# Expert blocks of 256 tokens beside the last attention tiles, set-up spread over the first tiles

## What was changed

Blocks hold 256 tokens, so there are 35 of them. The two stages share one step function on each engine: block `j` is handled at steps `64 + 9 + j` and after, beside what is left of attention. The first 12 blocks are scheduled from the counts after 52 tiles (`early`), and their rows are read before tiles 52 to 63 are sent; the other 23 are scheduled by `late`. All 4 hidden chunks of a block lie in two PSUM banks. A scatter no longer waits for the one before. The constants that the first tiles don't need, and the products of weights, move to steps 2 to 6; the pads of `qkp` and `vb` are copied by ScalarE. Many pieces of attention move by one step or to another place in their step.

```diff
-SKEW = 14
-BLOCK = 512
+START = 64
+EARLY = 12
+EARLY_TILES = 52
+BLOCK = 256
...
-            for t in range(TILES, TILES + SKEW):
+            for t in range(TILES, 112):
                 step(t, t % UNROLL, t // UNROLL)
...
-            sp.dma_start(cst[:], consts).then_inc(cst_loaded, 16)
-            for i in range(2):
-                sp.dma_start(qkp[i][:], consts[:, qlo:qhi]).then_inc(pads_loaded, 16)
-            for i in range(8):
-                sp.dma_start(vb[i][:], consts[:, vlo:vhi]).then_inc(pads_loaded, 16)
+            sp.dma_start(cst[:, 0:CFIRST], consts[:, 0:CFIRST]).then_inc(cst_loaded, 16)
...
+                if at(t, START + 14):          # and at START + 10, + 12 for rows 8 to 11, 4 to 7
+                    sp.wait_ge(S.early_done, 2)
+                    for n in range(2):
+                        sp.wait_ge(routed[n], 64 * ((EARLY_TILES // 4 + 1 - n) // 2))
+                    for j in range(0, 4):
...
+                j = t - START - 11             # TensorE: rows to experts and back
+                if block(t, j):
+                    after_block(pe, S.gA_done, j)
+                    for fc in range(FC):
+                        if fc == 2:
+                            after_block(pe, S.gB_done, j)
+                        m = mm(bC[:, 0:BLOCK], wr[j % 4][:, FF + fc * E:FF + (fc + 1) * E], gl[j % 2][:, fc, :], start=(fc == 0), stop=(fc == FC - 1))
+                j = t - START - 9
+                if block(t, j):
+                    for q in range(BK):
+                        m = tr(bA[:, q * P:(q + 1) * P], xr[j % 12][:, q, 0:E], K.ident)
+                j = t - START - 10
+                if block(t, j):
+                    for fc in (2, 3):
+                        m = mm(bS[:, fc * BLOCK:(fc + 1) * BLOCK], wr[j % 4][:, fc * P:(fc + 1) * P], xrT[j % 2][:], start=True, stop=True)
+                j = t - START - 9
+                if block(t, j):
+                    for fc in (0, 1):
+                        m = mm(bS[:, fc * BLOCK:(fc + 1) * BLOCK], wr[j % 4][:, fc * P:(fc + 1) * P], xrT[j % 2][:], start=True, stop=True)
...
+                j = t - START - 11             # GpSimd
+                if block(t, j):
+                    tt(rstd3[j % 2][:], ve3[j % 2][:], K.half[:, 0:BK], ALU.pow).then_inc(S.rstd3_done, 1)
+                for u, s in sent(t, k, 14):
+                    if live(u):
+                        if at(u, EARLY_TILES):
+                            for n in range(3):
+                                pool.wait_ge(rows_loaded[n], 64)
+                        Q.indirect_dma_start(xs, ...).then_inc(routed[s // 4 % 2], 16)
+                j = t - START - 12
+                if block(t, j):
+                    for q in range(BK):
+                        Q.indirect_dma_start(out, ...).then_inc(stored[j % 4], 16)
-                    after_routed(pool, routed, i, s - 1)
```

More of the change, by code:

```diff
@@ L129, in constants @@
     put("idstep", np.full((P, 1), UNROLL * P))
-    put("half", np.full((P, BK), -0.5))
+    put("half", np.full((P, 4), -0.5))
     qk = np.zeros((P, R + 1, G, SLOT), np.float32)
@@ L172, in after_dma, with after_sent @@
     eng.wait_ge(sems[s % 4], (i * (UNROLL // 4) + s // 4 + 1) * 16 * n)
+def after_sent(eng, sems, i, s):
+    if isinstance(i, int) and i * UNROLL + s < 0:
+        return
+    eng.wait_ge(sems[s // 4 % 2], (i + s // 8) * 64 + 16 * (s % 4 + 1))
 def after_routed(eng, sems, i, s):
@@ L178, in after_routed, with sent, block, after_block @@
         return
[L179 to L186, removed]
+    eng.wait_ge(sems[s // 4 % 2], (i + s // 8 + 1) * 64)
+def sent(t, k, lag):
+    u, s = t - lag, k - lag
+    if not isinstance(t, int) or not EARLY_TILES <= u < EARLY_TILES + 4:
+        return [(u, s)]
+    return [(EARLY_TILES + n, s - (u - EARLY_TILES - n)) for n in ((), (), (0, 1), (2, 3))[u - EARLY_TILES]]
+def block(t, j):
+    return isinstance(t, int) and 0 <= j < BLOCKS
+def after_block(eng, sem, j):
+    if j >= 0:
+        eng.wait_ge(sem, j + 1)
+def after_last_block(eng, *users):
+    for sem, j in users:
+        if 0 <= j < BLOCKS:
+            after_block(eng, sem, j)
+            return
+def rows_ready(eng, sems, j):
+    if j < EARLY:
+        eng.wait_ge(sems[j // 4], 64)
+    else:
+        eng.wait_ge(sems[j % 4], (64 if j % 4 < 3 else 0) + ((j - EARLY) // 4 + 1) * 16)
 def after_rows(eng, sem, turn):
-    if isinstance(turn, int) and turn < 0:
-        return
-    eng.wait_ge(sem, (turn + 1) * 16)
+    if turn >= 0:
+        eng.wait_ge(sem, (turn + 1) * 16)
 def known(eng, sem, i, k, s):
@@ L315, in build @@
         stored = [sem(f"stored{i}") for i in range(4)]
[L316 to L317 removed]
+        cst_loaded, lat_loaded = sem("cst_loaded"), sem("lat_loaded")
+        rest_loaded, padded = sem("rest_loaded"), sem("padded")
         def steps(eng, step):
@@ L325, in steps @@
                     step(i * UNROLL + k, k, i)
-            for t in range(TILES, TILES + SKEW):
+            for t in range(TILES, 112):
                 step(t, t % UNROLL, t // UNROLL)
[L329 to L343, removed]
+        program = ctx.enter_context(nc.Block())
+        @program.sync
         def _(sp):
@@ L363, in step @@
                 if live(u):
+                    after(sp, S.kv_ps, i, s - 4)
                     sp.dma_start(cT[s % 4][:], cT_t[u]).then_inc(c_loaded[s % 4], 16)
-                u, s = t - 4, k - 4
+                j = t - START - 13
+                if block(t, j):
+                    if j == 0:
+                        sp.wait_ge(S.early_done, 2)
+                    if j == EARLY:
+                        sp.wait_ge(S.late_done, 2)
+                    expert = sp.value_load(sched_i[0:1, 0, j:j + 1], min_val=0, max_val=EXPERTS - 1)
+                    after_block(sp, S.yT_sb, j - 4)
+                    sp.dma_start(wr[j % 4][:], wpack[expert]).then_inc(w_loaded[j % 4], 16)
@@ new lines, in step @@
+                if at(t, START + 10):
+                    sp.wait_ge(S.early_done, 2)
+                    for n in range(2):
+                        sp.wait_ge(routed[n], 64 * ((EARLY_TILES // 4 + 1 - n) // 2))
+                    for j in range(8, 12):
+                        row = sp.value_load(sched_i[0:1, 1, j:j + 1], min_val=0, max_val=DUMMY + (SPARE - 1) * BLOCK)
+                        sp.dma_start(xr[j][:], xs[bass.ds(row, BLOCK), :].rearrange("(p k) c -> p k c", k=BK)).then_inc(rows_loaded[2], 16)
@@ L371, in step @@
                     if at(u, 0):
-                        sp.wait_ge(pads_loaded, 160)
+                        sp.wait_ge(S.pads_done, 2)
+                    after(sp, S.vcp_done, i, s)
                     for bb in range(2):
@@ L390, in _ @@
-            steps(sp, step)
[L392 to L400, removed]
@@ L417, in load @@
[L417 to L429, removed]
+                if at(t, START + 20):
+                    sp.wait_ge(S.setup_p, 2)
+                    for n in range(SPARE):
+                        sp.dma_start(xs[DUMMY + n * BLOCK:DUMMY + (n + 1) * BLOCK, :].rearrange("(p k) c -> p (k c)", k=BK), padrows[:]).then_inc(padded, 16)
+                    sp.wait_ge(S.ends_done, 1)
+                    for e in range(EXPERTS):
+                        end = sp.value_load(ends_i[0:1, e:e + 1], min_val=e * REGION, max_val=e * REGION + TOKENS)
+                        sp.dma_start(xs[bass.ds(end, BLOCK), :].rearrange("(p k) c -> p (k c)", k=BK), padrows[:]).then_inc(padded, 16)
@@ L507, in step @@
                     mm(bA[:, 0:QKW + G * DH], xT[s % 4][:], wqkv[:], start=True, stop=True).then_inc(S.qkv_ps, 1)
+                u, s = t - 10, k - 10
+                if live(u):
+                    if at(u, 0):
+                        pe.wait_ge(S.setup_b, 6)
+                    after(pe, S.cx_done, i, s)
+                    after_last(pe, i, (S.base_done, s - 2, 4), (S.x2p_done, s - 1, 1), (S.cxT_sb, s - 1, 1))
+                    tr(bE[:, 0:P], cx[s % 2][:], K.ident)
+                    mm(bE[:, P:P + 4], om[s % 4][:], K.sel, start=True, stop=True).then_inc(S.cxT_ps, 1)
                 u, s = t - 3, k - 3
@@ L524, in step @@
                     tr(bD[:, 0:P], xq[s % 8][:, 0:P], K.ident).then_inc(S.q2T_ps, 1)
+                u, s = t - 2, k - 2
+                if live(u):
+                    for q in range(2, 4):
+                        m = mm(bS[:, 256 * q:256 * (q + 1)], qT_s[s % 2][:, P * q:P * (q + 1)], kfm[s % 2][:], start=True, stop=True)
+                    m.then_inc(S.s_hi, 1)
                 u, s = t - 10, k - 10
@@ L634, in _ @@
-            block_steps(pe, block_step, 2)
-        @block.scalar
+                j = t - START - 11
+                if block(t, j):
+                    after_block(pe, S.yT_sb, j)
+                    after_last_block(pe, (S.xrT_sb, j + 2), (S.res_done, j - 1))
+                    for q in range(BK):
+                        m = tr(bA[:, q * P:(q + 1) * P], yT[j % 2][:, q * P:(q + 1) * P], K.ident)
```

(209 more changed lines are left out.)

804 lines of the change are left out of this document (358 added, 446 removed).

## What the kernel has to compute

```python
x = layernorm(x + attention(x))              # rope, 16 heads, 4 KV heads, causal; 128 x 64 tokens of 128
x = layernorm(x + cross_attention(x, ctx))   # 16 heads, strided mask
idx  = argmax(softmax(x @ Wg + bg))          # one of 4 experts for each of the 8192 tokens
h    = gelu(x @ W1[e] + b1[e])               # 128 -> 512
y    = h @ W2[e] + b2[e]                     # 512 -> 128
x = layernorm(x + y[idx])
```

## Baseline

| | before |
|---|---|
| median of 3 runs | 732.98 us |
| profiled execution, its own time | 735.95 us |
| span of the profile | 733.7 us |
| TensorE busy | 645.2 us (88%) |
| VectorE / ScalarE / GpSimd busy | 560.6 / 510.7 / 425.9 us |

### Its profile

The page is one execution under the profiler, slowest core; times in us unless marked ns, Lnnn a source line. Parts: engine busy times, 40 slices in busy tenths (PEclk is TensorE's granted clock), DMA queues, the critical chain, the costliest instruction groups (busy, mean ns, idle before and its releaser), DMA issues. The chain is left out here.

```text
span 733.7 us, 17941 instructions
## 1 busy us (share of the span) xinstructions
PE 645.2 (88%) x4716; PEld 497.2 (68%) x4716; DVE 560.6 (76%) x2142; ACT 510.7 (70%) x2094; POOL 425.9 (58%) x665
## 2 busy tenths in 40 slices
PE   3599999999999999999999999997405999999970
PEld 2368888888888888888888888875302444444430
DVE  3456899999999999999999999998520565565550
ACT  0299999999999999999999999994102332332320
POOL 0243456777766776677677777664430466666563
PEclk9999999999999999999999999999556999999995
DMA  5112222232323232322222222222134344444100
GB/s 176 30 35 69 72 70 72 69 85 70 82 70 85 62 85 66 81 66 83 66 82 68 78 71 78 57 65 78 51 103 150 108 150 125 123 133 137 63 32 14
DMA packets 88690, 59.76 MB, mean 81 GB/s; under 512 B 45677, under 2 KB 72084, under 8 KB 88640
## 3 DMA queue, kind: packets, MB, share of 16 engines
q1 hardware_dynamic: 84160, 50.66, 25.3%
q0 software_dynamic: 4480, 8.53, 3.3%
HBM read 47.41 MB, written 11.46 MB: 80 GB/s over the span
## 5 line engine op out<-in xcount | busy, mean ns | idle before, releaser
L1176 POOL DMA_INDIRECT out<-on,ids x76 | 75.0, 987 | 56.2 <-issue 53.0
L1125 POOL TENSOR_TENSOR qkp<-ro 64x160 f32<-64x160 f32 x128 | 74.6, 583 | 55.0 <-DMA routed_rows<-x,ipos 24.2
L1157 POOL DMA_INDIRECT routed_rows<-x,ipos x64 | 68.7, 1073 | 37.5 <-POOL x L1147 31.0
L733 ACT ACTIVATE gl<-bS,wr 128x512 f32<-128x512 f32 x38 | 26.0, 687 | 75.9 <-PE bS L601 74.9
L461 PE MATMUL bS<-kfm,qT_s 128*128 128x256 f32 x256 | 66.9, 384 | 0.0
L535 PE MATMUL bS<-kfm,qT_s 128*128 128x256 f32 x256 | 66.6, 383 | 0.0
L692 ACT ACTIVATE pr<-bS,nmx 128x64 f32<-128x64 f32 x256 | 61.2, 353 | 0.0
L688 ACT ACTIVATE pr<-bS,nmx 128x64 f32<-128x64 f32 x256 | 59.7, 322 | 1.4 <-DVE nmx L1006 1.1
L658 ACT ACTIVATE pr<-bS,nmx 128x64 f32<-128x64 f32 x256 | 60.2, 337 | 0.0
L650 ACT ACTIVATE pr<-bS,nmx 128x64 f32<-128x64 f32 x256 | 59.1, 319 | 0.0
L1137 POOL TENSOR_TENSOR c<-pv 128x128 f32<-128x128 f32 x64 | 29.0, 454 | 48.4 <-DVE pv L915 47.8
(11 more groups left out here) (209 smaller groups left out, 2133.4 us busy)
## 6 DMA issues: line engine op xcount, KB each, us to landing
kv<-global_kv SPq DMA_DIRECT2D x128, 128.0 KB, 2.9
wr<-wpack SPq DMA_DIRECT2D x19, 514.5 KB, 3.4
xr<-routed_rows SPq DMA_DIRECT2D x19, 264.0 KB, 2.8
xT<-xT_in SPq DMA_DIRECT2D x64, 64.0 KB, 2.0
x_in<-x SPq DMA_DIRECT2D x64, 64.0 KB, 2.5
cT<-cT_in SPq DMA_DIRECT2D x64, 64.0 KB, 1.9
vb<-v_s SPq DMA_DIRECT2D x256, 4.0 KB, 1.8
routed_rows<-padrows SPq DMA_DIRECT2D x7, 264.0 KB, 2.5
```

The lines of the kernel that those rows point to most:

```text
L1125: tt(qkp[s % 2][rows, :].rearrange("p (m s) -> p m s", s=SLOT)[:, :, DH * bb:DH * (bb + 1)] .rearrange("p m (c j) -> p c m j", c=2), z[:, ...
L1157: Q.indirect_dma_start(xs, bass.IndirectOffsetOnAxis(ipos[s // 4 % 2][:, s % 4:s % 4 + 1], 0), x2[s // 4 % 2][:, s % 4, :], None, bounds_c ...
L1176: Q.indirect_dma_start(out, bass.IndirectOffsetOnAxis(ids[(k - 2) % 4][:, q:q + 1], 0), on[(k - 2) % 4][:, q, :], None, bounds_check=TOKEN ...
```

## Expected

TensorE was taken to bound the attention loop and the expert blocks. First block at 536 us, plus 146 for 36 steps gives 682, plus a tail of 15 gives 697, less about 7 at the start: 690 us, between 674 and 710.

## Measured

Change in run time: -2.9%.

The changed kernel takes 711.7 us (median of 4 runs, 710.73 to 712.69), against 733.3 before (median of 4 runs taken beside them): the ratio is 0.9705, with a 95% interval of 0.9687 to 0.9723. It is faster, by half of the forecast 43 us.

The account below looks back on a forecast made before the run.

Parts of the forecast that it names:

- The blocks: Expert blocks of 256 after attention: 4.05 us each with TensorE full, 36 steps or 146 us, ending at 682.
- The rival, 5.4 us for a block: Expert blocks: fixed costs hold each to 5.4 us, 36 steps take 194, kernel 738 us; slower in all given 0.04.
- GpSimd's 1.7 us for a scatter: GpSimd in the blocks: 1.7 us per scatter with idle time; two scatters and a power fit in about 3.9.
- Set-up and tail: Kernel's start: about 7 us less waiting for constants and products; its end, after the blocks: 15 us for 21 before.
- The wait of tile 52's scatter for the early rows may cost another 4: Drain after attention: this wait and the longer pipeline may add 4 us, moving block 0 from near 532 to 536.
- The attention loop stays bound by TensorE; I put nothing on its reordering: Attention loop: TensorE stays the limit, so its reordering was given no gain or loss.
- some 4 us: Hand-over to the experts: block 0 comes at step 73, some 4 us after the last context sum, near 532 us.

## Review

### Why the prediction was wrong

The forecast was 690 us with a range of 674 to 710; it came out at 711.7. The direction was right, and the sizes of three terms came near. Two steps failed. The main cause of the miss is a wait on GpSimd for early rows: it cost 14.9 us and was priced, with the longer pipeline, at 4.

**The blocks came near, with two errors that cancel.** The forecast was 4.05 us for a block of 256 and 146 us from the first transpose to the last one back; that stretch took 145.5 us, against 155.0 before. But the steady period is 3.89 us, and the first three blocks took 5.22, 6.67 and 4.63 while the granted clock was mostly below 1.00. So the sum is partly luck. Weights of unchanged size every 3.9 us did not hold it: the DMA engines were 62% busy there. The rival, 5.4 us for a block, did not come. The forecast also took GpSimd's 1.7 us for a scatter to hold a wait for the normalised rows. The row it was read from puts 53.0 of the 56.2 us of idle time down to no wait that the profile shows. Still the figure fell, to 1.28 us with its idle time, and GpSimd did not hold the block.

**Set-up and tail were nearly right.** The first tile starts 9.9 us earlier, of which 8.1 are left at tile 18 (forecast 7), and behind the last transpose the kernel needs 4.5 us less (forecast 6).

**"The wait of tile 52's scatter for the early rows may cost another 4" failed.** The wait, which GpSimd makes until the rows of the first twelve blocks are loaded, lasted 17.9 us on GpSimd and left TensorE idle for 15.4, because SyncE issues the last of the twelve loads at its step 78, where GpSimd wants them at its step 68, with 1.1 us from one load to the next, and because in GpSimd's program the context sums, which all other engines need, stand behind the scatter. With this wait alone taken away the kernel took 696.9 us, 14.9 less than with it, and the first expert transpose moved from 548.3 to 532.1 us. That run lies inside my range. I had seen the wait in the diff and priced it together with the longer pipeline at 4 us; I did not ask where the loads stand in the order of their engine. An order with the loads earlier on SyncE was not run.

**"The attention loop stays bound by TensorE; I put nothing on its reordering" failed.** The loop lost 11.8 us over tiles 18 to 63, 7.65 us for a tile against 7.38. TensorE, busy for all but 0.3 of 329 us before, stood at 97% after, and VectorE went from 96% to 98%. VectorE ran the same 27.5 instructions for a tile, but was busy with them for 7.46 us where it had been 7.09. Several with inputs in SBUF lasted longer: x, the normalised row that is scattered, 506 ns for 331; w, the softmax weights of the cross attention, 514 for 245; gr, a product of the gating, 770 for 440. A few got shorter, such as lg, the logits of the gating, 154 for 440. VectorE's longest step of four went from 7.88 to 9.02 us.

On GpSimd the addition that waits for a row position stood ahead of the context sums; moved behind them, alone, it gave back 4.9 us (706.8), and with the wait for the rows also gone 19.3 (692.4). The rest is open. Three more orders were tried on that last kernel: the scatter earlier on GpSimd (698.2), the normalised row earlier on VectorE (694.7), the last gating operations later (693.3). None brought the period under the 7.55 us that it had, and VectorE's work for a tile stayed between 7.36 and 7.41 us. In the last of them gr fell from 726 to 157 ns, but xq, the other normalised row, rose from 545 to 621 and pv, the weighted values, from 654 to 702. The scatter is not the only work of GpSimd that they meet. In the changed kernel gr lay beside GpSimd's operation that writes kfm, right behind the scatter, in ten of eleven cases, 0.79 us on average, and none of the orders moved that one. So what the traces show is that VectorE's instructions last longer where they meet GpSimd's, and that no single position carries the loss. That these meetings as a whole are its cause fits every trace but is not shown, since no run took them away.

**What the gain consists of.** From the last context sum to the first expert transpose there were 29.8 us before and 0.45 after, where the forecast had allowed some 4 us, besides the 4 for the wait and the longer pipeline. With the early blocks undone, so that every block waits for all routing, the kernel took 717.9 us, already 16 less than before the change, by the shorter set-up, the smaller blocks and the tail, less the loop's loss. The overlap itself added 6 us as built and adds 21 without its wait.

The two misses are worth 14.9 and, for the loop, 11.8 us. With 14.9 in the place of the 4 us the forecast would have been near 701, and with the loop's loss near 713, against 711.7 measured. The loop's loss is the part that the trace of before gave only a hint of, by VectorE's share of 96%.

### What to carry to other kernels

Price a new wait between two in-order engines by the place of both ends in their programs: the time is that at which the releasing engine reaches its instruction, and it holds everything that stands behind the wait. Before calling a loop bound by one engine, look at the second: with TensorE busy throughout and VectorE at 96%, a reordering that made VectorE's work for a tile 5% longer came with a period 3.6% longer. When work is moved into an idle gap, check that its guards don't widen the gap; here they took 15 of 21 us.

### What the runs showed of the hardware

Operations of VectorE with operands in SBUF can last longer when they meet GpSimd's work. In the kernel after, around one scatter, timelines of GpSimd and VectorE:

```profile
284.45 1.06 POOL L1261 DMA_INDIRECT routed_rows<-x,ipos  x1 [0.18 <-issue]
285.53 0.63 POOL L1274 TENSOR_TENSOR kfm<-kf,cst 128x256 f32<-128x256 f32 x1
```

```profile
284.72 0.81 DVE L1062 TENSOR_SCALAR x<-x2p,mv,rstd 128x128 f32<-128x128 f32 x1
285.42 0.79 DVE L1075 TENSOR_TENSOR gr<-ge,cst 128x16 f32<-128x16 f32 x1
```

Here x lies beside the scatter and gr beside the kfm operation behind it. The same x takes 0.33 us in another step (at 293.00 us), and gr 0.16 us once it is moved to where GpSimd is idle. Before the change gr lay beside the scatter and took 0.44 us. A meeting does not always cost time: at 293.26 us in the kernel after, xq ran within a scatter and took 0.34 us. The Trainium skill, GPSIMD Engine Reference, Key points, says that GpSimd shares its SBUF interfaces with VectorE, with contention for instructions that have two SBUF inputs or run in a two-port mode; gr has two such inputs, and its rows agree. The normalised row x has one tensor as input, and what makes it longer no run here isolates. Taking the delay from x alone did not shorten the period.

On SyncE a load whose address is first read into a register followed the one before after 1.1 us (four in 3.65 us), of which the load itself took 0.33 us. Twelve of them are about 13 us of one queue.

The granted clock of TensorE fell to 0.50, its level of 1.2 GHz, during the stall and stayed there in the drain behind it, from 532 to 548 us, with 6.7 us of work in 16. From 548 to 568 us, with the first blocks, it was 0.73 on average, and after that 1.00. Without the stall the drain ran at 0.50 too, from 520 to 532 us, with 6.1 us of work in 12.
